# A state-space recurrence in 512-token chunks, its sums moved from VectorE to TensorE and PSUM

## The diff under test

The recurrence part is laid out anew in chunks of 512 tokens, for every stage. For one state of a chunk there are four slots, one for each 128-token block and each channel tile. The turned block goes into a single PSUM tile `p_ht`; ScalarE moves it to SBUF, scaled by C (`evacuate`), and TensorE turns it back and adds it in PSUM (`p_y`, `add_back`), where it stays until the gate. In each slot ScalarE does the move first and then the exponential. The convolution becomes matmuls with diagonal weights, the norms go to GpSimd, and u * D a matmul into `p_y`. All remaining matmuls use the single PSUM tile `p_m`, one piece in each slot. The diff, cut to its core:

```diff
-CB = 8
+CB = 4
 CT = CB * P
+NC = TOK // CT
...
-        p_ht = ps("p_ht", [P, 2, DI])
-        p_f = ps("p_f", [P, DI])
-        p_b = ps("p_b", [P, DI])
+        p_y = ps("p_y", [P, KJ, CT])
         p_da = ps("p_da", [P, 2, CT])
+        p_ht = ps("p_ht", [P, DI])
+        p_m = ps("p_m", [P, CT])
...
+            def exp_da(c, par, n, j):
+                if n == 0 and j == 0:
+                    wait(eng, s["dt_ready"], c, lambda i: i + 1)
+
+                wait(eng, s["scan_done"], c, lambda i: NS * KJ * i + KJ * n + j - 1)
+                eng.activation(p_da[:, j % 2, :], dt[:, par, j, :], ACT.Exp,
+                               scale=a_neg[:, j, n:n + 1]).then_inc(s["da_done"], 1)
+
+            def evacuate(c, par, n, b):
+
+                wait(eng, s["fwd_done"], c, lambda i: NS * CB * i + CB * n + b + 1)
+                wait(eng, s["ret_done"], c, lambda i: NS * CB * i + CB * (n - 1) + b + 1)
+                eng.activation(hs[:, b, :], p_ht[:, :], ACT.Copy, scale=c_t[:, par, b, n:n + 1]).then_inc(s["evac_done"], 1)
...
+            def body(at, par, run):
+                front, main, back = at + -1, at + -2, at + -3
+                for n in range(NS):
+                    for b in range(CB):
+                        g = n * CB + b
+                        if n == 0:
+                            if run["back"]:
+                                evacuate(back, 1 - par, NS - 1, b)
+                        elif run["main"]:
+                            evacuate(main, par, n - 1, b)
+                        if run["main"]:
+                            exp_da(main, par, n, b)
+                        if run["front"]:
+                            if g in (1, 2):
+                                hT_copy(front, g - 1)
+                            if g in (4, 6, 8, 10):
+                                u_copy(front, (g - 4) // 2)
+                            if g in (14, 18, 22, 26):
+                                conv_copy(front, (g - 14) // 4)
...
+                            if g in (40, 41, 42, 43):
+                                dt_split(front, 1 - par, g - 40)
+                            if g in (45, 47, 49, 51):
+                                z_copy(front, 1 - par, (g - 45) // 2)
...
+                        if g == 26 and (run["front"] or run["main"]):
+                            if run["main"]:
+                                silu_z(main, par)
+                            if run["front"]:
+                                silu_u(front)
+                            eng.preload_act_table_set("natural_log_exp_and_others")
...
+                eng.tensor_tensor_scan(h[:, n % 2, j, :], p_da[:, j % 2, :], dbu[:, j // 2, j % 2, :],
+                                       h_last[:, n, j:j + 1], ALU.mult, ALU.add).then_inc(s["scan_done"], 1)
...
+            def turn_states(c, n, b):
+
+                if b == 0:
+                    wait(eng, s["scan_done"], c, lambda i: NS * KJ * i + KJ * (n + 1))
+                wait(eng, s["evac_done"], c, lambda i: NS * CB * i + CB * n + b)
+                for j in range(KJ):
+                    mm = eng.transpose(p_ht[:, j * P:(j + 1) * P], h[:, n % 2, j, b * P:(b + 1) * P], ident[:, :])
+                mm.then_inc(s["fwd_done"], 1)
+
+            def add_back(c, n, b):
+
+                if n == 0 and b == 0:
+                    wait(eng, s["gate_done"], c, lambda i: KJ * i)
+                wait(eng, s["evac_done"], c, lambda i: NS * CB * i + CB * n + b + 1)
+                for j in range(KJ):
+                    mm = eng.matmul(p_y[:, j, b * P:(b + 1) * P], hs[:, b, j * P:(j + 1) * P], ident[:, :],
+                                    start=(n == 0 and b == 0), stop=(n == NS - 1 and b == CB - 1),
+                                    is_transpose=True, skip_group_check=True)
+                mm.then_inc(s["ret_done"], 1)
...
+            def project_u(c, j, k):
+                if k == 0:
+                    if j == 0:
+                        wait(eng, s["hT_done"], c, lambda i: KD * (i + 1))
                     else:
+                        wait(eng, s["u_copied"], c, lambda i: KJ * i + j)
+                mm = eng.matmul(p_m[:, :], w_in[:, k, j * P:(j + 1) * P], hT[:, k, :], start=(k == 0), stop=(k == KD - 1))
...
+                        elif run["main"]:
+                            turn_states(main, n - 1, b)
...
+                            if g > 8:
+                                add_back(main, (g - 5) // CB, (g - 5) % CB)
...
+                        if run["front"]:
+                            if g in (0, 1):
+                                turn_x(front, g)
+                            if 2 <= g < 10:
+                                project_u(front, (g - 2) // KD, (g - 2) % KD)
+                            if 10 <= g < 26:
+                                convolve(front, (g - 10) // TAPS, (g - 10) % TAPS)
```

More of the change, by code:

```diff
@@ L138, in mamba @@
[L138 to L151, removed]
@@ new lines, in mamba @@
+        f_nb = sb("f_nb", [P, CB])
+        f_keep = sb("f_keep", [P, 2, CB])
+        stat = sb("stat", [P, 4, 2 * CB])
+        h0 = sb("h0", [P, CB, DM])
+        hT = sb("hT", [P, KD, CT])
+        u_pre = sb("u_pre", [P, KJ, HALO + CT])
+        u = sb("u", [P, KJ, CT])
+        sz = sb("sz", [P, 2, KJ, CT])
+        xd = sb("xd", [XD, CT])
+        c_t = sb("c_t", [P, 2, CB, NS])
+        e_abs = sb("e_abs", [P, KJ, CT])
+        e_one = sb("e_one", [P, KJ, CT])
+        dt = sb("dt", [P, 2, KJ, CT])
@@ L187, in mamba @@
-        s = {n: outer.enter_context(nc.semaphore(n)) for n in names}
[L189 to L222, removed]
@@ new lines, in mamba @@
+        hs = sb("hs", [P, CB, DI])
+        xb = sb("xb", [P, CB, DM])
+        yg = sb("yg", [P, KJ, CT])
+        b_keep = sb("b_keep", [P, 2, CB])
+        xh = sb("xh", [P, CB, DM])
+        m_st = sb("m_st", [P, CB, 6])
+        m_mv = sb("m_mv", [P, CB, 2])
+        m_ln = sb("m_ln", [P, CB])
+        m_r = sb("m_r", [P, CB])
+        m_nb = sb("m_nb", [P, CB])
+        n_st = sb("n_st", [P, CB, 6])
+        n_mv = sb("n_mv", [P, CB, 2])
+        n_ln = sb("n_ln", [P, CB])
+        n_r = sb("n_r", [P, CB])
@@ new lines, in mamba, with steps, run_of @@
+        s = {n: outer.enter_context(nc.semaphore(n)) for n in names}
+        def steps(eng, body):
+            first, pairs = 6, (NC - 2 - 6) // 2
+            def run_of(v):
+                return {"pre": v < NC, "front": 1 <= v < NC + 1, "main": 2 <= v < NC + 2, "back": 3 <= v}
+            for v in range(first):
+                body(Span(v, v, v), v % 2, run_of(v))
+            with eng.Fori(0, pairs) as i:
+                for v in (first, first + 1):
+                    body(Span(i * 2 + v, v, v + 2 * (pairs - 1)), v % 2, run_of(v))
+            for v in range(first + 2 * pairs, NC + 3):
+                body(Span(v, v, v), v % 2, run_of(v))
@@ new lines, in store_b, with load_b @@
+            def store_b(c):
+                hold(s["xd_copied"], c, lambda i: i + 1)
+                eng.dma_start(scan_b[:, bass.ds(c.i * CT, CT)], xd[RANK:RANK + NS, :]).then_inc(s["b_stored"], 16)
+            def load_b(c, q):
+                hold(s["b_stored"], c, lambda i: 16 * (i + 1))
+                hold(s["dbu_done"], c, lambda i: 2 * NS * i + 2 * NG * (q - 1))
+                rows = scan_b[q * NG:(q + 1) * NG, bass.ds(c.i * CT, CT)]
+                eng.dma_start(b_rows[:, q % 2], rows.unsqueeze(0).to_broadcast([P, NG, CT]))\
+                   .then_inc(s[f"b_loaded{q % 2}"], 16)
@@ new lines, in store_rows @@
+            def store_rows(c, dram, rows, done, count, stored):
+                hold(s[done], c, lambda i: count * (i + 1))
+                eng.dma_start(tokens_of(dram, c), rows).then_inc(s[stored], 16)
+            load_x(Span(0, 0, 0), 0)
+            for dst, src in loads:
+                eng.dma_start(dst, src).then_inc(s["loaded"], 16)
+            def body(at, par, run):
+                front, main, back = at + -1, at + -2, at + -3
+                if run["back"]:
+                    load_xb(back)
+                if run["main"]:
+                    load_b(main, 2)
+                    load_b(main, 3)
+                if run["pre"] and at.hi < NC - 1:
+                    load_x(at + 1, 1 - par)
+                if run["front"]:
+                    store_b(front)
+                if run["back"]:
+                    store_rows(back, x1_d, x1[:, :, :], "x1_done", 1, "x1_stored")
+                if run["front"]:
+                    load_b(front, 0)
+                if run["back"]:
+                    store_rows(back, xn_d, xn[:, :, :], "xn_done", CB, "xn_stored")
+                if run["front"]:
+                    load_b(front, 1)
@@ L299, in _ @@
+            steps(eng, body)
+            eng.wait_ge(s["x1_stored"], 16 * NC)
+            eng.wait_ge(s["xn_stored"], 16 * NC)
         @block.gpsimd
@@ L364, in _, with scaled, norm @@
-            slots(eng, body)
+            eng.wait_ge(s["consts_pool"], 4)
```

(239 more changed lines are left out.)

814 lines of the change are left out of this document (262 added, 552 removed).

## The program it belongs to

```python
h = layernorm(layernorm(x)) * ln_g + ln_b
u, z = split(h @ W_in)                       # 512 channels each
u = silu(causal_conv(u, 4 taps) + conv_b)
dt, Bm, Cm = split(u @ W_xproj)              # 16, 16, 16
dt = softplus(dt @ W_dt + b_dt)              # 512 channels
for t in tokens:                             # state hc: 512 channels x 16
    hc = exp(dt[t] * A) * hc + (dt[t] * u[t]) * Bm[t]
    y[t] = sum over the 16 states of hc * Cm[t]
y = (y + u * D) * silu(z)
x = x + layernorm(x' + y @ W_out)            # x': the first layernorm of x
...                                          # router and experts, unchanged
```

## The kernel as it stood

| | |
|---|---|
| median of 3 executions | 4891.95 us (4888.19 to 4893.38) |
| the profiled execution: its own time | 4894.11 us |
| its span | 4891.4 us |
| TensorE matmul busy | 3108.2 us (64%) |
| VectorE busy | 3415.5 us (70%) |
| ScalarE busy | 2101.4 us (43%) |
| GpSimd busy | 2846.9 us (58%) |

### Its profile

One profiled execution on the slowest core, in us unless ns is written; L12 is line 12 of the kernel. 1 busy time (PEld: TensorE's weight loads), 2 busy tenths in 40 slices (PEclk: granted clock), 3 DMA queues, 4 the chain that ended last, 5 costly groups with the idle time before them and its releaser, 6 DMA issues. The chain is left out here.

```text
span 4891.4 us, 67962 instructions
## 1 busy us (share of the span) xinstructions
PE 3108.2 (64%) x16348; PEld 2630.9 (54%) x16349; DVE 3415.5 (70%) x4278; ACT 2101.4 (43%) x3911; POOL 2846.9 (58%) x1879
## 2 busy tenths in 40 slices
PE   4555666666666666666655552400999999999940
PEld 3444555555555555555544441200888888888840
DVE  2699999999999999999999946200555555555534
ACT  5555554555554555554543332000444444444420
POOL 4677666666666666666654405576566666666630
PEclk8666776777777676776777675555999999999975
DMA  0101111111110111111111106855666666666644
GB/s 25 32 29 35 35 37 33 38 39 39 39 34 31 38 39 39 39 34 32 36 37 42 36 26 247 274 194 182 197 178 179 173 171 175 180 179 179 175 100 150
DMA packets 239009, 461.97 MB, mean 94 GB/s; under 512 B 21576, under 2 KB 201936, under 8 KB 228704
## 3 DMA queue, kind: packets, MB, share of 16 engines
q1 hardware_dynamic: 151968, 356.59, 20.9%
q0 software_dynamic: 53184, 71.08, 8.7%
q10 hardware_dynamic: 33792, 33.56, 2.5%
HBM read 335.02 MB, written 126.12 MB: 94 GB/s over the span
## 5 line engine op out<-in xcount | busy, mean ns | idle before, releaser
L754 PE MATMUL p_ht<-ident,h 128*128 128x128 f32 x4096 | 906.2, 365 | 924.1 <-DVE h L628 483.7
L317 POOL TENSOR_TENSOR dbu<-w_ring,b_rows 128x1024 f32<-128x1024 f32 x512 | 1201.5, 2362 | 165.3 <-DVE h L628 155.7
L754 PEld LDWEIGHTS p_ht<-ident,h 128*128 128x128 f32 x4096 | 673.7, 190 | 1106.2 <-DVE y_acc L650 526.5
L628 DVE TENSOR_TENSOR_SCAN h<-p_da,h_last,dbu 128x1024 f32<-128x1024 f32 x512 | 1195.2, 2334 | 6.5 <-POOL dbu L317 6.5
L650 DVE SCALAR_TENSOR_TENSOR y_acc<-p_ht,c_ring,y_acc 128x512 f32 (+1 forms) x1024 | 741.1, 736 | 192.8 <-PE p_ht L754 192.6
L382 ACT ACTIVATE p_da<-dt_ring,a_neg 128x1024 f32 (+1 forms) x512 | 571.4, 1116 | 213.7 <-DVE h L628 188.9
L1495 POOL DMA_INDIRECT y_d<-res,tokens x284 | 444.8, 1566 | 366.8 <-ACT res L1407 205.5
L1436 DVE TENSOR_SCALAR gate<-p_g,b_gu 128x512 f32<-128x512 f32 x284 | 211.9, 746 | 419.9 <-PE p_g L1327 419.8
L1485 POOL TENSOR_TENSOR act_lo<-act,act_hi 128x512 fp32r<-128x512 f32 x284 | 404.2, 1530 | 127.3 <-ACT act_hi L1400 125.1
L326 POOL TENSOR_TENSOR conv_tmp<-u_pre,chan 128x512 f32<-128x512 f32 x192 | 200.3, 1043 | 467.1 <-ACT u_pre L450 465.7
L1327 PE MATMUL p_o<-dn,act_hi 128*128 x2272 | 418.9, 285 | 15.5 <-ACT res L1407 15.4
(11 more groups left out here) (188 smaller groups left out, 6084.1 us busy)
## 6 DMA issues: line engine op xcount, KB each, us to landing
gu<-gu_d SPq DMA_DIRECT2D x71, 2048.0 KB, 8.6
b_rows<-scan_b SPq DMA_DIRECT2D x128, 512.0 KB, 3.8
x_rows<-xs_d SPq DMA_DIRECT2D x71, 516.0 KB, 8.4
rows<-xn_d ACTq DMA_DIRECT2D x64, 512.0 KB, 4.3
gu_d<-gu_cut SPq DMA_DIRECT2D x8, 2048.0 KB, 7.9
x_in<-in_x SPq DMA_DIRECT2D x64, 128.0 KB, 2.0
x_again<-in_x SPq DMA_DIRECT2D x64, 128.0 KB, 3.5
x_d<-x SPq DMA_DIRECT2D x64, 128.0 KB, 1.7
```

The source lines that it names most:

```text
L317: eng.tensor_tensor(dbu[:, j, :], w_ring[:, j, chunk_cols(q)], b_rows[:, bass.ds(ring(q, 2), 1), :].rearrange("p a d -> p (a d)"), ALU.mul ...
L628: eng.tensor_tensor_scan(h[:, half, j, :], p_da[:, j % 2, :], dbu[:, j, :], h_last[:, bass.ds(q.i % NS, 1), j:j + 1].rearrange("p a c -> p ...
L754: mm = eng.transpose(p_ht[:, g % 2, j * P:(j + 1) * P], h[:, half, j, g * P:(g + 1) * P], ident[:, :])
```

## On the chip

Run time went up by 8.5%.

The changed kernel took 5304.16 us (median of 4 executions, 5298.28 to 5308.62), the kernel before 4890.07 us beside it: a ratio of 1.0847, with a 95% interval of 1.0828 to 1.0866. It is 8.5% slower.

A forecast was written before the change was run, and what follows sets the result against it. The prediction took a chain through ScalarE's order and single banks as the bound: 16 chunks of 200 us, 3200 + 145 filling and draining + 1945 after the recurrence = 5290 us, 8 in 10 between 4900 and 5560.

The forecast's parts named there:

- chain through ScalarE: In the recurrence: turn, move, exponential and scan wait on one another in series, 200 us per 512-token chunk.
- a faster outcome: Side work hides in the waits and the clock stays high: 155 us a chunk, 4570 us; chance of faster 0.15.
- no engine's own work would be the limit: In the recurrence, 16 chunks break even at 175 us each, so no engine's work is too long.
- A block without other work: One block's turn, move, turn in the recurrence, with hand-overs: 1.3 to 1.8 us.
- the end of a state: Every fourth block, ScalarE's order puts move, exponential, scan and turn in series: 3.2 to 3.75 us.
- a wait for a copy: TensorE waits for ScalarE's copy from the shared bank, behind move and exponential: 1.8 to 2.2 us more.
- Single instructions: Per instruction in a 512-token chunk: scan about 1.17 us on VectorE, move and exponential about 0.59 us on ScalarE.
- The clock: TensorE's granted clock in the recurrence, expected at about 0.7 because TensorE is stalled.
- slow side matmuls: TensorE's side matmuls in the recurrence, run at 1.2 GHz, add about 18 us a chunk.
- The long waits: Double copies, waits for VectorE, SiLU with table loads and long softplus passes add about 29 us a chunk.
- the 14 blocks that wait for a copy: In about 14 of a chunk's 64 blocks TensorE waits for ScalarE's copy: 25 to 31 us more.
- Filling and draining: Time for filling and draining the recurrence besides its 16 chunks, estimated at 145 us.

## Afterwards

### Why the prediction was right

The prediction was 5290 us, slower than before, from a chain through ScalarE of 200 us for each of 16 chunks; measured were 5304 us and 205.1 us a chunk. A "gap" below is the time from the start of one of ScalarE's moves to the start of the next; a chunk has 64.

The main cause is ScalarE's order in each slot: move (a turned block, scaled, from PSUM to SBUF), exponential (for the next scan), copy (out of the bank of the other matmuls). The move needs the block that TensorE has turned and thereby, at a state's end, the last scan. The exponential behind it does not need that scan, but waits for the move, and so the next state's first scan waits for turn, move and exponential. With the exponential ahead of the move, and nothing else changed, the kernel took 4746.89 us instead of 5304.16, and was 2.9% faster than the kernel before.

The second cause is the single bank that all other matmuls share. TensorE waits for a copy that ScalarE has behind move and exponential, and the next turn stands behind that matmul. With the copies ahead of both, and nothing else changed, the kernel took 4917.88 us; with both orders 4545.49. That last kernel takes 158.2 us a chunk, close to the 155 us and 4570 us that the prediction gave for a faster outcome, with the side work hidden in the waits; the change as written did not have the order for it.

Point by point:

- That no engine's own work would be the limit was right. In the recurrence VectorE's busy share fell from 93% to 48%, and the highest is TensorE's 69%. With two thirds of the matmuls that turn back left out, the time was 5308.46 us in one execution, against 5304.16.
- The chain's links were sized well. A block without other work was put at 1.3 to 1.8 us and takes 1.44, or 1.74 with a full matmul; the end of a state was put at 3.2 to 3.75 and takes 3.33; a wait for a copy was put at 1.8 to 2.2 us more and costs 3.59 - 1.74 = 1.85. Single instructions were put too low: the scan takes 1.28 us for 1.17, move and exponential 0.69 and 0.68 for 0.59. That makes no engine the limit, since 64 moves and 64 exponentials are 88 us of a chunk's 205.1.
- The clock was put at about 0.7 of full speed and was 0.83 in the recurrence, so TensorE was less often slow than forecast. What the 18 us put down for slow side matmuls came to was not measured.
- The long waits (double copies, waits for VectorE, SiLU and softplus) were put at 29 us a chunk. Against 1.74 us a block, the three gaps with two copies cost 3 x 3.98 = 11.9 us and the gap with SiLU and its table loads 8.21 - 1.74 = 6.5. The two waits for VectorE's addition cost (5.00 - 1.74) + (6.20 - 1.74) = 7.7, and three softplus passes, in gaps of 3.05, 3.00 and 3.09 us, 3.9. The late end of softplus on VectorE adds 7.48 - 3.33 = 4.2, and the gap with the router's matmuls 4.49 - 1.74 = 2.8. That is 37 us. But the first four of these gaps also hold a wait for one copy, 1.85 us each, which may belong to another term of the prediction, the 14 blocks that wait for a copy. Without it the sum is 30 us, so whether this term was too low is open. These rows show where two copies fall into a block (the timeline of the kernel after):

```profile
1229.20 0.69 ACT L412 ACTIVATE hs<-p_ht,c_t 128x512 f32<-128x512 f32 x1 [1.92 <-PE p_ht L729]
...
1229.79 0.68 ACT L405 ACTIVATE p_da<-dt,a_neg 128x512 f32<-128x512 f32 x1
1230.40 0.68 ACT L482 ACTIVATE dt<-p_m,chan 128x512 f32<-128x512 f32 x1
...
1230.97 0.68 ACT L483 ACTIVATE e_abs<-p_m,chan 128x512 f32<-128x512 f32 x1
...
1231.80 2.04 PE L816 MATMUL p_m<-xd,w_dt 16*128 16x512 f32 x2 [2.20 <-ACT e_abs L483]
...
1233.77 1.11 PE L729 MATMUL p_ht<-ident,h 128*128 128x128 f32 x4
...
1234.92 0.69 ACT L412 ACTIVATE hs<-p_ht,c_t 128x512 f32<-128x512 f32 x1 [3.27 <-PE p_ht L729]
```

  Six links in a row take 5.72 us. During the matmul (2.04 us) and the turn (1.11 us) after the wait the granted clock is 0.50; at 1151.27 us, with 1.00 granted, the turn takes 0.60 us.
- Filling and draining were put at 145 us and came to 144: 110.1 us pass before the first move, and 33.7 from the start of the last, at 3317.7 us, to the end of the recurrence at 3351.4. But the chunks are not all alike. Between the first move and the last lie 3207.5 us, 74 less than 16 chunks of 205.1. The last chunk, into which no channel work of a next one falls, takes 150.5 us from its first move to its last, and the first chunk 190.5 to the first move of the second. These 74 us nearly cancel the 82 us by which 16 chunks of 205.1 us exceed 16 of 200, so part of the closeness of the sum is luck.

The Trainium skill, in "Perfetto Trace Analysis", section "Identifying the Most-Contended Engine", says that the engine with the highest occupancy should be optimised first. Here that was not enough by itself: VectorE was the busiest in the recurrence by far, its busy time in 1000 us fell from 928.86 to 482.78, and the time rose by 8.5%. It fell only when ScalarE's order was changed too, to 4746.89 us with the exponential first and to 4545.49 with the copies first as well. The same page of the Trainium skill says in section "Matmuls" that independent matmul groups should rotate through PSUM banks, so that emptying one overlaps the next group's matmuls. The trace shows what one bank costs, 3.59 us for a block where the next group waits for the copy and 1.74 where it does not; no run had a second bank.

### What to carry to other kernels

When work moves off the busiest engine, follow one period of the new loop link by link, through every engine's order, before trusting the busy times: here every engine had room (the busiest was busy 69%), and the loop was longer. In a list that an engine works off in order, put first what already has its data; an instruction that waits for the end of the loop holds up everything behind it. Where two stages share one buffer, make the copy out of it before the other work of that slot, not after; here that alone took off 386 us.

### What the runs showed of the hardware that was not expected

- A small VectorE instruction was held for the length of a GpSimd one. In the timeline of the kernel after:

```profile
1205.26 2.36 POOL L307 TENSOR_TENSOR dbu<-w,b_rows 128x1024 f32<-128x1024 f32 x1
...
1205.48 2.16 DVE L600 SCALAR_TENSOR_TENSOR f_keep<-f_mv,f_keep 128x4 f32<-128x4 f32 x1
...
1228.37 0.14 DVE L600 SCALAR_TENSOR_TENSOR m_nb<-m_mv,m_r 128x4 f32<-128x4 f32 x1
```

  The same operation on 128x4 elements takes 0.14 us with GpSimd idle and 2.16 us beside a GpSimd multiplication, which ends at 1207.62 us, 0.02 us before it. It is so each time: of its 48 executions in the trace, the 13 that start beside such a multiplication take 2.14 to 2.16 us and the 35 others at most 0.16. The scans, which read one of their operands from PSUM, take 1.28 us beside such multiplications and without them. Why the small one is held was not tested.
- Half the length is not half the scan: 1.281 us for 512 elements, 2.334 for 1024.
- The granted clock did not follow TensorE's busy share alone. From 1000 to 2000 us of each trace it was 0.71 with 63.0% busy in the kernel before, but 0.76 with 63.6% in the kernel with less turning back; with the copies first it was 0.87 at 73% busy, with the exponential first 0.85 at 76%.
